# Reading the experts' rows back on one queue, after a planned number of sends

**Profile.** One profiled execution on the slowest core, in us unless ns is written; L12 is line 12 of the kernel. 1 busy time (PEld: TensorE's weight loads), 2 busy tenths in 40 slices (PEclk: granted clock), 3 DMA queues, 4 the chain that ended last, 5 costly groups with the idle time before them and its releaser, 6 DMA issues.

```text
span 1052.7 us, 22838 instructions
## 1 busy us (share of the span) xinstructions
PE 926.4 (88%) x6344; PEld 694.1 (66%) x6345; DVE 875.3 (83%) x2279; ACT 827.6 (79%) x2262; POOL 551.1 (52%) x483
## 2 busy tenths in 40 slices
PE   1569999999999999999999999999998637999990
PEld 0347787878777787778777777778776514555550
DVE  6999999899999999999999999998998776343334
ACT  4689999989898999989898989999896355343330
POOL 3655565665656575665656565666665212323230
PEclk9589999999999999999999999999998859999996
DMA  9600120000000000000000000000015468877767
GB/s 353 259 1 1 38 115 11 7 10 5 12 4 15 0 15 5 10 10 5 10 5 15 0 15 0 15 10 5 10 62 126 136 178 165 159 170 155 165 135 260
DMA packets 94120, 70.28 MB, mean 67 GB/s; under 512 B 65680, under 2 KB 88464, under 8 KB 92272
## 3 DMA queue, kind: packets, MB, share of 16 engines
q1 hardware_dynamic: 77600, 47.97, 17.1%
q10 hardware_dynamic: 13072, 12.50, 4.3%
q0 software_dynamic: 3408, 9.34, 2.8%
HBM read 43.01 MB, written 15.53 MB: 56 GB/s over the span
## 4 chain that ended last, share of the span: by engine, by line
PE 47%; issue 20%; POOL 13%; DVE 11%; DMA 5%; ACT 2%; SPq 1%; ACTq 1%; POOLq 0%; DVEq 0%
PE ps_qkv L354 8%; PE ps_s L336 6%; PE ps_y L386 6%; PE ps_o L398 6%; POOL sfac L904 5%; PE ps_qkv L1068 4%; PE ps_pT L373 3%; POOL rows L878 3%; PE ps_qT L413 3%; POOL pp L896 2%; PE ps_s L1081 2%; PE ps_qT L1068 2%; PE ps_o L1081 2%; DVE yb L725 2%; PE ps_pT L1068 2%
## 5 line engine op out<-in xcount | busy, mean ns | idle before, releaser
L904 POOL TENSOR_TENSOR sfac<-svar,neghalf 128x6 f32<-128x6 f32 x128 | 254.5, 1988 | 175.3 <-DVE svar L737 175.3
L354 PE MATMUL ps_qkv<-w_parts,xq 128*128 128x512 f16 (+1 forms) x1024 | 194.2, 334 | 23.0 <-DVE w_parts L587 20.1
L515 ACT ACTIVATE pp<-ps_s,nmax 128x128 f32<-128x128 f32 x512 | 185.2, 404 | 18.4 <-DVE nmax L720 15.2
L896 POOL TENSOR_TENSOR pp<-pp,rinv 128x512 f32<-128x512 f32 x128 | 133.8, 1045 | 108.8 <-DVE rinv L716 108.4
L354 PEld LDWEIGHTS ps_qkv<-w_parts,xq 128*128 128x128 bf16 x1024 | 101.7, 100 | 80.8 <-issue 28.9
L336 PE MATMUL ps_s<-qkT 128*128 128x128 f32 x1024 | 136.6, 277 | 0.0
L386 PE MATMUL ps_y<-wp_parts,catq 128*128 128x256 f16 x1024 | 133.6, 274 | 2.4 <-DVE catq L782 2.4
L398 PE MATMUL ps_o<-pT,vv 128*128 128x256 f32 x512 | 132.7, 382 | 0.2 <-DVE yb L725 0.2
L543 ACT ACTIVATE qkT<-ps_qT,lnq 128x512 f32<-128x512 f32 x128 | 105.9, 827 | 27.6 <-PE ps_kT L413 27.6
L336 PEld LDWEIGHTS ps_s<-qkT 128*128 128x128 f32 x1024 | 125.8, 194 | 0.1
L742 DVE TENSOR_TENSOR work<-work,sfac 128x768 f32<-128x768 f32 x128 | 123.0, 961 | 0.0
(11 more groups left out here) (178 smaller groups left out, 1817.0 us busy)
## 6 DMA issues: line engine op xcount, KB each, us to landing
w_parts<-in_wunit SPq DMA_DIRECT2D x7, 1024.0 KB, 10.1
w_raw<-in_wup SPq DMA_DIRECT2D x5, 1024.0 KB, 4.8
qkT<-rows ACTq DMA_DIRECT2D x39, 129.0 KB, 2.5
wp_parts<-in_wpunit SPq DMA_DIRECT2D x7, 512.0 KB, 16.0
rows<-in_pads SPq DMA_DIRECT2D x8, 387.0 KB, 8.5
ctx_raw<-in_ctxT SPq DMA_DIRECT2D x16, 128.0 KB, 2.0
w_raw<-in_wup ACTq DMA_DIRECT2D x2, 1024.0 KB, 10.4
h_all<-in_x SPq DMA_DIRECT2D x1, 1920.0 KB, 17.3
```

The source lines that it names most:

```text
L354: last = nc.tensor.matmul(dst, xq[:, version, c, :], wt[:, u, c, lo:lo + w], start=(c == 0 and half == 0), stop=(c == KC - 1 and half == 1))
L515: last = nc.scalar.activation(pp[:, k % 2, j, :], ps_s[:, j * P:(j + 1) * P], ACT.Exp, bias=nmax[:, k % 2, j:j + 1], scale=1.0, accum_out= ...
L896: nc.gpsimd.tensor_tensor(pp[:, k % 2, :, :], pp[:, k % 2, :, :], rinv[:, k % 2, :].unsqueeze(2).to_broadcast([P, UH, P]), ALU.mult).then_ ...
L904: nc.gpsimd.tensor_tensor(sfac[:, k % 2, :], svar[:, :], neghalf[:, :], ALU.pow).then_inc(s.fac, 1)
```

**Starting point.**

| what | value |
|---|---|
| time, median of 3 runs | 1056.54 us (1055.52 to 1056.74) |
| the profiled execution's own time | 1054.45 us |
| its span in the profile | 1052.7 us |
| VectorE's first addition of returned rows | starts at 1036.32 us of the span |
| DMA traffic from 1036 to 1045 us | 352 GB/s |

**Computes.**

```python
def _L0_ffn_ref(x, gate_w, w1, w2, w3):      # E = 8 experts, FFN = 512, TOP_K = 2
    xf = x.reshape(-1, input_shape[-1])
    logits = xf @ gate_w.T
    probs = jax.nn.softmax(logits.astype(jnp.float32), axis=-1)
    weights, selected = jax.lax.top_k(probs, TOP_K)
    weights = weights / weights.sum(axis=-1, keepdims=True)
    onehot = jax.nn.one_hot(selected, E, dtype=x.dtype)
    cw = jnp.einsum('tk,tke->te', weights, onehot)
    out = jnp.zeros_like(xf)
    for e in range(E):
        g = jax.nn.silu(xf @ w1[e].T)
        u = xf @ w3[e].T
        y = g * u @ w2[e].T
        out = out + cw[:, e:e + 1] * y
    return out.reshape(input_shape)
...
x = x + _L0_xattn_ref(_layernorm(x, axis=-1), ctx_2048, ...)
x = x + _L0_ffn_ref(_layernorm(x, axis=-1), ...)
```

**Patch.** VectorE computes four numbers more in the plan, into `goal`: for each of the four send semaphores, 16 times the number of tiles with tokens that count on it. SyncE reads them into registers behind its last transpose and waits for them in place of the full count. It then issues all sixteen loads itself; ScalarE issues none and no longer waits for the sends. SyncE waits for the full count at the very end.

```diff
+SENDS = 4
...
+        nc.vector.tensor_tensor(goalf[:, :], src[:, E_ - 1:E_].to_broadcast([P, SENDS]), c_sb[:, C_TILE:C_TILE + SENDS],
+                                ALU.subtract).then_inc(s.planned, 1)
+        dve.wait_ge(s.planned, 14)
+        nc.vector.tensor_scalar(goalf[:, :], goalf[:, :], 1.0 / SENDS, 0.5 - 0.5 / SENDS, ALU.mult, ALU.add).then_inc(s.planned, 1)
+        dve.wait_ge(s.planned, 15)
+        nc.vector.tensor_scalar(goalf[:, :], goalf[:, :], 2.0 ** 23, None, ALU.add).then_inc(s.planned, 1)
+        dve.wait_ge(s.planned, 16)
+        nc.vector.tensor_scalar(m.goal[:, :], goalf[:, :], 2.0 ** 23, 16.0, ALU.subtract, ALU.mult).then_inc(s.planned, 1)
...
-    R = 4
+    R = SENDS
...
+    def tokens_sent(eng):
+        eng.wait_ge(a.s.planned, 17)
+        goals = [eng.value_load(m.goal[0:1, i:i + 1], min_val=16, max_val=16 * ((NT - i + R - 1) // R)) for i in range(R)]
+        for i in range(R):
+            eng.wait_ge(sent[i], goals[i])
...
     def sync(sp):
...
-        all_sent(sp)
+        tokens_sent(sp)
         for i in range(B // PAIR):
-            rows_back(sp, i, 0)
+            for k in range(K_TOP):
+                rows_back(sp, i, k)
         for i in range(0, B // PAIR, 2):
             result(sp, i, s.stored0)
         sp.wait_ge(s.stored0, 16 * B // PAIR // 2)
+        all_sent(sp)
...
     def scalar(act):
...
         rounds(act, slot, LAST)
-        all_sent(act)
-        for i in range(B // PAIR):
-            rows_back(act, i, 1)
         for i in range(1, B // PAIR, 2):
             result(act, i, s.stored1)
         act.wait_ge(s.stored1, 16 * B // PAIR // 2)
```

More of the change, by code:

```diff
@@ L195, in attention @@
     jump = sq[:, NT * E_:2 * NT * E_].rearrange("p (t e) -> p t e", e=E_)
+    goalf = sb("goalf", [P, SENDS])
     tail = sb("tail", [P, K_TOP, 2])
@@ L1238, in sem @@
             return es.enter_context(nc.semaphore(name))
-        names = ("h_all ident c_sb w_parts wp_parts w_hi w_lo wp_hi wp_lo cntb expi rowi rows ybuf w_raw wp_raw "
+        names = ("h_all ident c_sb w_parts wp_parts w_hi w_lo wp_hi wp_lo cntb expi rowi goal rows ybuf w_raw wp_raw "
                  "xwork vv up_raw down_raw xw_in xp_in xw_hi xw_lo xp_hi xp_lo")
@@ L1253, in build @@
             sb("rowi", [P, NT], mybir.dt.int32),
+            sb("goal", [P, SENDS], mybir.dt.int32),
             nc.dram_tensor("rows", (E_ * REG + SPARE * P, RW), fp32).ap(),
```

**Predicted.** The prediction took a serial tail behind the last token tile as the bound. Loads 6.2 us earlier, less 0.5 us for one queue, sum to a gain of 5.7 us: 1050.8 us, range 1048.8 to 1053.2.

**Outcome.** The edit hardly moved the run time (-0.3%).

The kernel with the change takes 1052.64 us (median of 20 runs) against 1055.53 us for the kernel before (median of 20 runs). The ratio is 0.997, with a 95% interval of 0.9963 to 0.9978: about 2.9 us are gained. The profiled execution after has a span of 1050.9 us.

A forecast was written before the change was run, and what follows sets the result against it.

The forecast's parts named there:

- What bounds the tail: Behind the last token tile: one serial tail, SyncE only waiting for all 39 sends; starting its loads earlier gives 6.2 us.
- What sets the new start: Start of SyncE's loads: its own program order, not the sends, sets it at 1026.5 us; 36 token tiles estimated.
- The price of the register reads: Four register reads on SyncE behind its last transpose, ahead of the first load: 0.7 us allowed.
- One queue for sixteen loads: Loads on SyncE alone: pair 0 comes 0.5 us later; sixteen issues take 7.8 us against 12.4 us of additions.
- later pairs are not held up: Loads in the tail: sixteen issues at 0.49 us each take 7.8 us, less than the 12.4 us of additions.
- The stores on SyncE: End of the tail: SyncE's stores start behind its loads, with slack; no cost was counted.
- The four operations on VectorE in the plan: In the plan: four small VectorE operations run while TensorE waits for its first tile; no cost was counted.
- The way to slower, one queue at half the rate: Loads in the tail: at half of 353 GB/s, 4.2 MB take 24 us, ending near 1059 us; chance of slower 0.04.

**Why the prediction was right in kind and too large in size.**

**What bounds the tail: right.** The prediction said that behind the last token tile the kernel is a serial tail, that SyncE sits idle until all 39 sends have landed, and that an earlier start of the loads moves the end. This is what gained the 2.9 us: counted from the end of SyncE's last transpose, the first load came 3.7 us earlier and the end of the span 2.9 us. With the register reads put ahead of the first transpose the first load came another 3.0 us earlier, and the kernel took 1049.57 us, 6.65 us under the 1056.22 us of the kernel before beside it.

**What sets the new start: right.** It was to be SyncE's own order of work, not the sends. The estimate was 36 tiles with tokens; there are 35, and their sends had landed: the waits behind the reads take 0.03 us.

**The price of the register reads: wrong, and this is the step that failed.** 0.7 us was allowed for four reads on SyncE, with no measured time behind it. They took 3.0 us, from 1026.90 to 1029.94 in the trace after, all of it between the last transpose and the first load. That is 2.3 of the 2.8 us by which the predicted gain of 5.7 was too large. It is also why the measured gain is only 2.9 us: the change could start its loads almost at once and started them 3.2 us late; with these reads alone moved to where SyncE has nothing to do, the first load followed the transpose by 0.17 us and the gain more than doubled, from 2.9 to 6.65 us. The trace of before had a price. SyncE issues the padding rows with one register read each, eight times, and this is that line in the kernel before, then the loads of its registers and the issues alone (ns, minimum, median and maximum):

```profile
804.50 10.99 SPq L289 DMA_DIRECT2D rows<-in_pads x8
```

```profile
L288 SPq TENSOR_LOAD <-padi x8: 265/280/479, 803.5 to 814.0; - x8
L289 SPq DMA_DIRECT2D rows<-in_pads x8: 586/605/740, 804.5 to 814.7; - x8
```

Eight issues at a median of 0.605 us are 4.8 of the 10.99 us; the 6.2 us left hold seven reads and what stands between them and the issues, 0.9 us each. Four at that price are 3.5 us, and the forecast would have been a gain of 2.9 us. That this is the measured gain to the tenth would have been luck: 3.5 us is more than the reads took, and the single queue was priced too low by nearly as much. The Trainium skill (DMA: Bandwidth & Descriptors, section "Latency and other measured facts") gives about 600 ns as the floor of a `tensor_load`. With the reads put ahead of the first transpose, where SyncE waits anyway, the trace agrees: 0.57 us from one read to the next, (852.3 - 850.6) / 3. Behind the last transpose it is more, 0.82 us, (1029.37 - 1026.90) / 3.

**One queue for sixteen loads: right in sign, wrong in where it costs.** The prediction took off 0.5 us because the second half of the first pair is issued later, and held that later pairs are not held up. In the traces it is the other way round. The first pair is not late: VectorE's first addition starts 3.36 us behind the first load with one queue, 3.57 with two. Later pairs are: with one queue VectorE waits 1.56 us for the second pair and 0.56 and 0.57 us for the last two (with two queues 0.71 us, once), and the sixteen additions take 14.3 us, not 12.4. Of this 0.9 us is left at the end of the span, 20.83 us behind the first load against 19.95, as the stores behind the last addition take 3.2 us and not 4.0. That the 0.5 us came near 0.9 is luck. With the wait undone and the single queue kept, the tail was as long (20.76 us), with no spare tile's work beside it. The loss is in the first 6 us: in the second two microseconds one queue brings the DMA engines to 249 GB/s and two bring them to 369. The stores on SyncE were to have slack behind the loads: the first pair was added up at 1034.84 and its store issued at 1039.04; whether this adds to the longer tail was not separated. The Trainium skill (the same page, "Rules for kernel authors") says that spreading DMAs over several issuing engines adds no bandwidth and saves only time to issue. Past the first 6 us this case agrees, as both versions reach 384 GB/s; ahead of that the measured rates differ.

**The four operations on VectorE in the plan: right, as far as the traces tell.** The first matmul behind the plan starts at 858.44 us in the trace after and at 858.60 before. From the plan's first operation to the end of SyncE's last transpose the trace before has 180.9 us and the four traces with these operations 181.0 to 181.9, a scatter in which a cost of some tenths could hide.

**The way to slower, one queue at half the rate: did not happen.** Half of the 353 GB/s of the first slice would have been 177. The single queue carried loads at 317 GB/s in its third stretch of two microseconds.

**The time came nearer than the gain, by luck.** The forecast was taken off 1056.54 us, the median of three runs; over twenty runs the kernel before took 1055.53 us. So the time missed by 1.8 us and the gain by 2.8.

**Neither part gains alone.** One queue with the full wait gained nothing that can be told (ratio 1.0003, 0.9992 to 1.0015); nor did the wait by number on half of the loads, with the other half still behind the full count on ScalarE (0.9995, 0.9982 to 1.0008). Together they gain 2.9 us. Two queues that both wait by number were not run; in the trace after, ScalarE's last work on the spare tiles ends at 1030.79 us, so loads behind it would not have started earlier than those of SyncE.

**What to carry to other kernels.**

A number that is read into a register is a serial cost on the queue that reads it, here 0.6 to 0.9 us each; place the read where that queue waits anyway, not between the event and the work that it should release. Before pricing such a read, look for one elsewhere in the same trace: the interval of issues that each take one read gives it. In a tail that is bound by traffic, count from the first transfer: what moved that for all loads moved the end here, while an earlier start of half of them moved nothing, as each addition needs both halves.

**What the runs showed of the hardware that was not expected.**

The last spare tile's send took 2.42 us to land with nothing else moving (54 GB/s in all) and 5.03 us beside loads of 256 KB each (297 GB/s; eight loads were issued early on SyncE, the other eight waited for all sends). In the kernel after, beside its own loads, it took 4.7 us.

In the run that loads everything on one queue but waits for all sends, TensorE slowed down in the last spare tile. Stretches of that run: the matmuls, the pause, and the last twelve matmuls.

```profile
1022.00:1026.80 4.80, 4.68 (x33) 2.90 (x31) 1.75 (x8) 1.60 (x3) 1.35 (x3) 1.00 0.39 85
1026.80:1029.28 2.48, 0.00 (x0) 0.00 (x1) 0.00 (x0) 0.47 (x1) 2.17 (x3) 0.93 0.73 159
1029.28:1032.10 2.82, 2.74 (x12) 1.65 (x12) 0.00 (x0) 0.04 (x1) 0.00 (x0) 0.50 0.13 47
```

TensorE had waited 2.5 us for a transpose, the granted clock fell from 1.00 to 0.50 (2.4 to 1.2 GHz) within that pause, and the twelve matmuls took 2.74 us, against 1.48 in the kernel after at a clock of 1.00. That is the 1.3 us by which this run's first load came later than expected (8.2 us behind the last transpose, against 6.95 before). Whether its other executions had the same dip was not seen.

Behind the last transpose two of the four register loads took 0.82 and 0.52 us and the other two 0.26 and 0.27; put ahead of the first transpose, at 850 us, all four took 0.27 or 0.28. Why, and why the single queue's traffic dips 3 us behind its first load (131 GB/s; 138 in the run with the full wait), stays open.
